# The first expert tile's first chunks computed among the last steps of the token phase, and another order of weight splitting in the small tiles

### Which function is being tuned?

```python
h = tok(x, h0)                      # two stride-2 wavelet low-pass levels: (32, 750, 256) -> (32, 192, 256)
h = h + attn(layernorm(h), ...)     # k = x Wk, r = x Wr, decaying recurrence over time, sigmoid(r) * y, then Wo
h = h + ffn(layernorm(h), ...)      # top 2 of 8 experts per token

def ffn(x):
    logits = x @ router_w + router_b
    scores, idx = top_k(logits, 2); gates = softmax(scores)
    combine = gates put at idx, zero elsewhere
    for e in range(8):
        hid = relu(x @ W1[e] + b1[e])          # 256 -> 1024
        out += (hid @ W2[e] + b2[e]) * combine[..., e]   # 1024 -> 256
```

### Which lines change?

- Buffers: `hid`, `hhi`, `hlo`, `b1` and the accumulators' PSUM banks are now common to both blocks, laid over buffers of the first (`wk`, `wr`, `wseq`, `pp`, `dl`, `xnT`, `kpad`), which are no longer read by then. The first tile's rows are transposed into `kr_ps`, and its `hp` is `conv_ps`.
- In the last drain round but one (pair 15 at its router, pair 14 at its places), PE does `up` of chunks 0 and 1 of the first tile before pair 15's `transpose_2`, and `down` of chunk 0 and `up` of chunk 2 behind its `logits`. ACT's `first_hidden` and DVE's `first_halves` do the matching relu and splits; DVE's split of the rows and one weight piece moves a round ahead.
- The first tile's weights are split in the order of `PIECES`, six of the eight low pieces in the first block and two in the second. The second block leaves out what is already done.
- In a small tile DVE splits the next tile's low weight pieces in another order: none at chunk 5 and none before `x_low` at chunk 6, piece 5 behind it, and pieces 6 and 7 at chunk 7.

```diff
@@ -102,6 +102,8 @@
...
 XS = 3
+UP_AHEAD, DOWN_AHEAD, LOW_AHEAD = 3, 1, 6
+PIECES = (0, 2, 4, 1, 3, 5, 6, 7)
 N_PLACE = 9
@@ -139,9 +141,32 @@
...
+        with ExitStack() as passing:
+            def short(name, shape):
+                return passing.enter_context(nc.sbuf_tensor(name, shape, F32))
+
+            self.wk, self.wr = short("wk", [P, HC, C]), short("wr", [P, HC, C])
+            self.wseq, self.pp, self.dl = short("wseq", [P, SEQ, TP]), short("pp", [P, SEQ, TP]), short("dl", [P, SEQ, T])
+            self.xnT, self.kpad = short("xnT", [P, HC, PAIR_TOK]), short("kpad", [P, 2, SEQ, TP])
+        self.hid = sb("hid", [P, 2, TS])
+        self.hhi, self.hlo = sb("hhi", [P, 4, TS], F32R), sb("hlo", [P, 4, TS], F32R)
+        shared = 2 * HC * C + 2 * SEQ * TP + SEQ * T + HC * PAIR_TOK + 2 * SEQ * TP
+        assert shared >= 10 * TS
+        self.rest_of_shared = sb("rest_of_shared", [P, shared - 10 * TS])
+        self.b1 = sb("b1", [P, 2, FC])
+
+
+        self.conv_ps, self.wo_ps, self.kr_ps = ps("conv_ps", 2), ps("wo_ps", 2), [ps("kr_ps0"), ps("kr_ps1")]
+        self.tp_ps, self.cnt_ps = ps("tp_ps"), ps("cnt_ps")
+        self.hp = [self.conv_ps[:, 512 * n:512 * n + 512] for n in range(2)]
+
         def sem(name):
...
+        self.hp_done, self.hid_done, self.hhi_done, self.hlo_done = sem("hp_done"), sem("hid_done"), sem("hhi_done"), sem("hlo_done")
+        self.b1_done, self.acc_done = sem("b1_done"), sem("acc_done")
         self.idx_ready = sem("idx_ready")
...
@@ -294,7 +313,9 @@
...
         t0 = Tile(-1, 1)
-        xt = [conv_ps[:, 512 * k:512 * k + TS] for k in range(HC)]
+        xt = [kr_ps[k][:, 0:TS] for k in range(HC)]
+        hp, hid, hhi, hlo, b1 = tables.hp, tables.hid, tables.hhi, tables.hlo, tables.b1
+        hp_done, hid_done, hhi_done, hlo_done, b1_done = tables.hp_done, tables.hid_done, tables.hhi_done, tables.hlo_done, tables.b1_done
@@ -540,16 +561,27 @@
...
-            def first_weights(pieces):
+            def first_weights(turns):
                 act.wait_ge(tables.w_in[0], 16)
                 act.wait_ge(conv_done, PAIRS)
-                for k in pieces:
+                for k in [PIECES[n] for n in turns]:
                     act.activation(tables.whi0[:, k * PIECE:(k + 1) * PIECE], tables.raw[:, 0, k * PIECE:(k + 1) * PIECE], ACT.Copy).then_inc(whi_done, 1)
...
                     act.activation(tables.xhi0[:, k, :], xt[k], ACT.Copy).then_inc(xhi_done, 1)
+
+            def first_hidden(c):
+                act.wait_ge(hp_done, c + 1)
+                if c == 0:
+                    act.wait_ge(b1_done, 1)
+                    act.wait_ge(kr_done, 4 * PAIRS)
+                    act.wait_ge(diffs, N_DIFF * PAIRS)
+                    act.wait_ge(exps, N_EXP * PAIRS)
+                if c >= 2:
+                    act.wait_ge(hlo_done, c - 1)
+                act.activation(hid[:, c % 2, :], hp[c % 2], ACT.Relu, bias=b1[:, 0, c:c + 1]).then_inc(hid_done, 1)
@@ -584,10 +616,15 @@
...
                     gate(p4)
+                if not p3:
+                    first_hidden(2)
                 if p1:
...
                     norm_2(p3)
+                if p3 and not p2:
+                    first_hidden(0)
+                    first_hidden(1)
                 if p1:
@@ -604,8 +641,8 @@
...
                 if p2 and not p1:
+                    first_rows()
                     first_weights(range(3, FC))
-                    first_rows()
                 if p2:
@@ -699,12 +736,35 @@
...
             def first_rows():
-                pe.wait_ge(h_taken, PAIRS)
+                pe.wait_ge(kr_taken, 4 * PAIRS)
                 pe.wait_ge(tables.x_in[0], 16 * R)
...
                     last.then_inc(xt_done, 1)
+
+            def first_up(c):
+                if c == 0:
+                    pe.wait_ge(h_taken, PAIRS)
+                    pe.wait_ge(xlo_done, HC)
+                    pe.wait_ge(wlo_done, 2)
+                if c >= 2:
+                    pe.wait_ge(hid_done, c - 1)
+                n = 0
+                for k in range(HC):
+                    at = k * FF + c * P
+                    for w_, x_ in ((tables.whi0, tables.xhi0), (tables.wlo0, tables.xhi0), (tables.whi0, tables.xlo0)):
+                        last = pe.matmul(hp[c % 2], w_[:, at:at + P], x_[:, k, :], start=n == 0, stop=n == 3 * HC - 1)
+                        n += 1
+                last.then_inc(hp_done, 1)
+
+            def first_down():
+                pe.wait_ge(hlo_done, 1)
+                pe.wait_ge(wlo_done, 3)
+                for r in range(R):
+                    for n, (h_, w_) in enumerate(((hhi, tables.whi0), (hhi, tables.wlo0), (hlo, tables.whi0))):
+                        pe.matmul(kr_ps[r // 2][:, (r % 2) * C:(r % 2 + 1) * C], h_[:, 0, r * P:(r + 1) * P], w_[:, W2AT:W2AT + C],
+                                  start=n == 0 and r % 2 == 0, stop=False, skip_group_check=True)
@@ -742,6 +802,9 @@
...
                     ranks(p4)
+                if p3 and not p2:
+                    first_up(0)
+                    first_up(1)
                 if p1:
@@ -751,6 +814,9 @@
...
                     logits(p3)
+                if p3 and not p2:
+                    first_down()
+                    first_up(2)
                 if p2:
@@ -1032,15 +1098,28 @@
...
-            def first_weights(pieces):
-                if 0 in pieces:
+            def first_weights(turns):
+                if 0 in turns:
                     dve.wait_ge(t1_done, HC * PAIRS)
...
                     dve.wait_ge(zeroed, 16 * (FILL + 2))
-                for k in pieces:
-                    a = slice(k * PIECE, (k + 1) * PIECE)
-                    dve.wait_ge(whi_done, k + 1)
+                for n in turns:
+                    a = slice(PIECES[n] * PIECE, (PIECES[n] + 1) * PIECE)
+                    dve.wait_ge(whi_done, n + 1)
                     dve.tensor_tensor(tables.wlo0[:, a], tables.raw[:, 0, a], tables.whi0[:, a].bitcast(F32), ALU.subtract).then_inc(wlo_done, 1)
+
+            def first_bias():
+                dve.wait_ge(tables.w_in[0], 16)
+                dve.tensor_copy(b1[:, 0, :], tables.raw[:, 0, B1AT:WROW]).then_inc(b1_done, 1)
+
+            def first_halves(c):
+                if c == 0:
+                    dve.wait_ge(kr_done, 4 * PAIRS)
+                    dve.wait_ge(exps, N_EXP * PAIRS)
+                dve.wait_ge(hid_done, c + 1)
+                dve.tensor_copy(hhi[:, c, :], hid[:, c, :]).then_inc(hhi_done, 1)
+                dve.wait_ge(hhi_done, c + 1)
+                dve.tensor_tensor(hlo[:, c, :], hid[:, c, :], hhi[:, c, :].bitcast(F32), ALU.subtract).then_inc(hlo_done, 1)
@@ -1220,8 +1299,9 @@
...
                 if p3 and not p2:
-                    first_weights(range(6, FC))
-                    first_rows()
+                    first_halves(0)
+                    first_halves(1)
+                    first_weights(range(4, LOW_AHEAD))
                 if p3:
@@ -1239,7 +1319,9 @@
...
                 if p2 and not p1:
-                    first_weights(range(3, 6))
+                    first_bias()
+                    first_rows()
+                    first_weights(range(3, 4))
                 if p2:
@@ -1326,15 +1408,15 @@
...
+SMALL_ORDER = [(0,), (1,), (2,), (3,), (4,), (), (), (6, 7)]
+
+
 def experts(nc, ew, b2, out, rows, lists, tables):
...
         return ctx.enter_context(nc.sbuf_tensor(name, shape, dt))
-
-    def ps(name):
-        return ctx.enter_context(nc.psum_tensor(name, [P, 512], F32))
@@ -1344,26 +1426,25 @@
-        hhi, hlo = sb("hhi", [P, 4, TS], F32R), sb("hlo", [P, 4, TS], F32R)
+        hid, hhi, hlo = tables.hid, tables.hhi, tables.hlo
-        acc = [[ps(f"acc{s}{i}") for i in range(R // 2)] for s in range(2)]
-        hp = [ps("hp0"), ps("hp1")]
+        acc = [[b[:, 0:512] for b in tables.kr_ps], [tables.wo_ps[:, 512 * n:512 * n + 512] for n in range(2)]]
+        hp, xt = tables.hp, [tables.tp_ps, tables.cnt_ps]
+        hp_done, hid_done, hhi_done, hlo_done = tables.hp_done, tables.hid_done, tables.hhi_done, tables.hlo_done
@@ -1477,12 +1558,13 @@
...
                 for c in range(FC):
-                    act.wait_ge(hp_done, j.at(FC, c + 1))
-                    if c == 0:
-                        act.wait_ge(b1_done, j.at(1, 1))
-                    if p.exists() or c >= 2:
-                        act.wait_ge(hlo_done, j.at(FC, c - 1))
-                    act.activation(hid[:, c % 2, 0:j.r * P], hp[c % 2][:, 0:j.r * P], ACT.Relu, bias=b1[:, j.s, c:c + 1]).then_inc(hid_done, 1)
+                    if not j.first() or c >= UP_AHEAD:
+                        act.wait_ge(hp_done, j.at(FC, c + 1))
+                        if c == 0:
+                            act.wait_ge(b1_done, j.at(1, 1))
+                        if p.exists() or c >= 2:
+                            act.wait_ge(hlo_done, j.at(FC, c - 1))
```

(63 more changed lines are left out.)

### What does the profiler show before the change?

The page is one execution under the profiler, slowest core; times in us unless marked ns, Lnnn a source line. Parts: engine busy times, 40 slices in busy tenths (PEclk is TensorE's granted clock), DMA queues, the critical chain, the costliest instruction groups (busy, mean ns, idle before and its releaser), DMA issues.

```text
span 999.7 us, 17999 instructions
## 1 busy us (share of the span) xinstructions
PE 904.7 (90%) x5742; PEld 770.9 (77%) x5742; DVE 795.7 (80%) x2036; ACT 607.7 (61%) x1166; POOL 567.7 (57%) x463
## 2 busy tenths in 40 slices
PE   5789889888874699999999999999999999999995
PEld 3466556556553599999999999989999999998995
DVE  2699899999999687777877877787787787778773
ACT  2698888888876355555655655565565555465552
POOL 1113556577765636565755765675574676467633
PEclk8999899999996699999999999999999999999998
DMA  9625353465213145554645664475465566557532
GB/s 315 220 96 159 99 164 128 128 198 177 83 51 130 49 148 170 154 149 129 148 130 146 204 162 122 133 215 151 128 147 147 147 192 147 122 139 227 136 37 32
DMA packets 73266, 143.92 MB, mean 144 GB/s; under 512 B 9069, under 2 KB 62430, under 8 KB 69242
## 3 DMA queue, kind: packets, MB, share of 16 engines
q0 software_dynamic: 31136, 99.92, 37.3%
q1 hardware_dynamic: 42074, 43.30, 13.5%
HBM read 111.36 MB, written 31.83 MB: 143 GB/s over the span
## 4 chain that ended last, share of the span: by engine, by line
PE 59%; DVE 4%; issue 1%; POOL 1%; ACT 0%; DMA 0%; DVEq 0%; POOLq 0%
PE hp L1520 29%; PE acc L1532 28%; PE xt L1507 2%; DVE wlo L1566 1%; DVE hhi L1796 1%; DVE ysum L1606 1%; DVE xlo L1570 1%; POOL out_rows L1445 0%; DMA out_rows<-yout,dest 0%; POOL out_rows L1453 0%; DVE hlo L1798 0%; ACT hid L1485 0%; ACT yout L1475 0%; DVEq L1569 0%; DVEq L1601 0%
## 5 line engine op out<-in xcount | busy, mean ns | idle before, releaser
L1485 ACT ACTIVATE hid<-hp,b 128x512 f32<-128x512 f32 (+1 forms) x248 | 159.1, 641 | 300.6 <-PE hp L1520 300.6
L1532 PE MATMUL acc<-whi,hhi 128*128 128x256 f32 x876 | 245.5, 280 | 0.0
L1532 PE MATMUL acc<-wlo,hhi 128*128 128x256 f32 x876 | 245.2, 280 | 0.0
L1532 PE MATMUL acc<-whi,hlo 128*128 128x256 f32 x876 | 245.1, 280 | 0.0
L1796 DVE CAST hhi<-hid 128x512 fp32r<-128x512 f32 (+1 forms) x240 | 102.5, 427 | 135.8 <-ACT hid L1485 135.8
L1445 POOL DMA_INDIRECT out_rows<-yout,dest x108 | 181.0, 1676 | 44.6 <-issue 43.0
L1520 PE MATMUL hp<-xhi,whi 128*128 128x512 f32 (+1 forms) x496 | 186.2, 375 | 9.1 <-DVE xlo L1570 5.8
L165 POOL DMA_INDIRECT expert_lists<-tokens,slots x96 | 138.5, 1443 | 83.7 <-DVE slots L1078 55.0
L1520 PE MATMUL hp<-xlo,whi 128*128 128x512 f32 (+1 forms) x496 | 183.8, 371 | 0.0
L1520 PE MATMUL hp<-xhi,wlo 128*128 128x512 f32 (+1 forms) x496 | 183.2, 369 | 0.0
L1532 PEld LDWEIGHTS acc<-wlo,hhi 128*128 128x128 f32 x876 | 165.4, 189 | 8.5
(11 more groups left out here) (217 smaller groups left out, 1416.1 us busy)
## 6 DMA issues: line engine op xcount, KB each, us to landing
frames<-in_x SPq DMA_DIRECT2D x32, 512.0 KB, 5.7
frames<-in_x SPq DMA_DIRECT2D x32, 256.0 KB, 6.3
token_rows<-xs SPq DMA_DIRECT2D x16, 388.5 KB, 4.4
out_rows<-h SPq DMA_DIRECT2D x16, 384.0 KB, 2.7
expert_lists<-setup SPq DMA_DIRECT2D x12, 280.0 KB
h<-token_rows,tile_tid POOLq DMA_INDIRECT x110, 5.6
out_rows<-yout,dest POOLq DMA_INDIRECT x110, 4.0
expert_lists<-tokens,slots POOLq DMA_INDIRECT x96
```

The lines of the kernel that those rows point to most:

```text
L1485: act.activation(hid[:, c % 2, 0:j.r * P], hp[c % 2][:, 0:j.r * P], ACT.Relu, bias=b1[:, j.s, c:c + 1]).then_inc(hid_done, 1)
L1532: last = pe.matmul(acc_of(j, r), h_[:, c % 4, r * P:(r + 1) * P], w_[j.s][:, at:at + C], start=c == 0 and n == 0 and (r % 2 == 0 or j.last ...
```

### What were the times without the change?

| | before |
|---|---|
| time, median of 3 runs | 998.52 us (997.31 to 1000.79) |
| time of the profiled execution | 1001.46 us |
| span in its profile | 999.7 us |
| PE busy | 904.7 us (90%) |
| PEld busy | 770.9 us (77%) |
| DVE busy | 795.7 us (80%) |
| ACT busy | 607.7 us (61%) |
| POOL busy | 567.7 us (57%) |
| mean granted TensorE clock | 0.958 of full speed |

### What did the forecast say?

From about 340 us on PE was taken as the bound; before, at the seam, PE waits on the last pair's chain through ACT and DVE. 998.5 - 5.5 (seam) - 4.5 (small tiles) = 988.5 us, range 984.5 to 994.

### Faster or slower?

The edit saved 0.7% of the run time.

The kernel with the change takes 992.77 us (median of 10 runs, 991.71 to 993.74), against 999.71 us for the kernel before (10 runs, 997.31 to 1000.96). The ratio is 0.993, 95% interval 0.992 to 0.994: 6.9 us faster, clear of noise and less than the 10 us forecast, with the time inside the stated range.

The account below looks back on a forecast made before the run.

Parts of the forecast that it names:

- The small tiles' term: In the small tiles, fewer weight splits ahead of the next tile's low rows remove most of PE's 5.8 us wait: about 4.5 us.
- The seam's term: At the seam of the two blocks, work moved off PE behind it into pauses ahead gains about 5.5 us net.
- the clock stays up: Before the seam, two ups may run fast and keep the clock up; 2.7 us of logits shrink by about 1 us.
- a slower end that the prediction described: Seam: clock stays half, ups overrun pause, last ranks held back 2.4 us, first tile gives nothing back: about 1002 us.
- a stall of 1 to 2 us at the second or third down: In the first tile DVE becomes the limit, so PE stalls 1 to 2 us at the second or third down.

### Why was the prediction right in direction and range, and its gain too large by 3 us?

The forecast was 988.5 us, 10 us less than 998.5 us, from two gains: 5.5 us at the seam, where the token block ends and the expert block starts, and 4.5 us in the small expert tiles. Measured were 6.9 us (999.71 to 992.77 us), and 8.0 us between the two traces at the start of the last tile. The time came out 4.3 us above the forecast, of which 1.2 us are the kernel before itself, which took 999.71 us and not 998.5.

**Main cause.** The new order in the small tiles brings the most. With it alone the kernel took 993.1 us against 1001.21 us before (ratio 0.9917, 0.9901 to 0.9934), and the traces show 7.40 us gained from the start of tile 1 to that of tile 30, the last. The work moved ahead of the barrier brings 4.62 us by the start of tile 1 in the pair of traces; over nine traces, counted from a common event just ahead of the seam, it is 3.7 to 4.7 us. The buffers' new addresses in SBUF take back 4.04 us: that is what the kernel before lost over the same tiles when nothing but these buffers was moved (1005.83 against 1001.21 us, ratio 1.0039, 1.0025 to 1.0054). From tile 1 to the last tile the two parts measured one at a time add up: 7.40 - 4.04 = 3.36 us, against 3.34 us (4.62 to 7.96) in the trace of the whole change.

**What the sum left out.** The prediction added up moved work and removed waits, and had no term for the new buffer declarations. They put the hidden rows where the second set of weights had been, and matmuls of unchanged shape then run at another pace: away from the small tiles, odd big tiles (which use the second set of weights) take 22.33 instead of 22.00 us and even ones 23.16 instead of 23.33 us. In the odd tiles the slower ones are the `down` matmuls, from hidden rows to output, with 119.7 instead of 116.3 ns from one start to the next. PSUM banks are not it (put back, the lengths stayed). Shifts of 128 bytes and of 1,920 bytes are not it (0.03 and 0.04 us), nor is the place of the second weights (at their new addresses, with the hidden rows still behind them, 21.97 us). Of ten kernels traced, the five with the longer odd tiles, and only these, have the hidden rows below the second weights. In the Trainium skill, page "SBUF — State Buffer", section "SBUF: two separate sides", TensorE is said never to wait for another engine's port, and no term is given for where a buffer lies in a partition. The lengths measured here depend on it all the same, by 1.5% of a tile. Why is open: in the even tiles `up` matmuls whose operands had not moved went faster by 4.5 ns each, so the matmul's own addresses can't be all of it, and the hidden rows alone at the low place were not tried.

**The small tiles' term was right in mechanism and too small.** The prediction took 5.8 us in five waits for the next tile's low rows, at most 1.2 us each, and counted 4.5 us of it. Measured were 1.2 us at each of six small tiles, 7.4 us in all. The sixth wait, 1.1 us, stood in the same list under "issue" instead of under its releaser, and nothing had to be deducted: the pieces of weight splitting that were put off cost the next tile nothing (21.63 us in both). Half a microsecond of the 7.4 stands in no listed wait.

**The seam's term was nearly right, by errors that cancel.** 5.5 us were forecast, 4.62 measured (3.7 to 4.7 by the count above).
- Forecast: the clock stays up once the first two ups (a chunk's matmuls from rows to hidden rows) follow the long projection, so the last pair's chain gets faster. It held that far: the two ups ran from 322.27 to 325.6 us, the logits behind them took 2.03 us instead of 2.73 us, and the last choice was ready at 333.83 us, where PE had waited for it until 334.82 us before. Then PE was half idle (2.51 us busy of 5), and the first down and the third up, from 330.81 to 336.08 us, ran at a granted clock of 0.50.
- So half of the way to a slower end that the prediction described came true: the last ranks were ready to run at 333.83 us and began at 336.08 us, 2.25 us late, where it had put 2.4 us. The first matmul behind the barrier came 1.33 us later than before. With these two pieces left behind the barrier it passed 1.7 us sooner, yet tile 1 began 1.3 us later. Their price is lower than what they bring.
- Forecast: a stall of 1 to 2 us at the second or third down, because DVE has the table first. PE was busy there without a pause; the stall is one of 0.8 us at the other end of the tile, where DVE was just done with the second tile's low rows.
- The first tile from its first matmul behind the barrier to the second tile's took 23.47 us before (337.33 to 360.80) and 17.52 us after (338.66 to 356.18): 5.95 us less. Taking off the 1.33 us by which the barrier was late leaves 4.62 us.

**Luck.** The small tiles' term was 2.9 us too low, the seam's 0.9 us too high, and the missing term for the addresses is 4.0 us. The first of these covers most of the last, and the range holds only by that: with the small tiles' gain as forecast the time would have been about 995.7 us (an estimate, 992.77 + 2.9), above the range's end at 994.

### What carries over to other kernels?

Look at how long unchanged, repeated units of work take (here one expert tile) before and after a change. A step in them, however small, adds up over the loop. Here such a step, in tiles whose schedule was unchanged, was what led to the buffers. When a change makes buffers common to two stages, their addresses move; move the buffers alone in the old kernel to price that before crediting or blaming the schedule. Compare the mean times of single groups of matmuls as well: they say which ones changed pace. When an engine has waits of the same kind at every turn of a loop, count also the ones that the profile lists under "issue".

### What did the runs show of the hardware?

- Moving buffers in SBUF changed the pace of matmuls that are otherwise the same. In odd big tiles (from tile 5 on, away from the small ones) the lengths were 22.00 us in the old layout and 22.33 us in the new, in even ones 23.33 and 23.16 us, with a granted clock of 1.00 and no listed wait in either. The odd tiles lost it in their `down` matmuls (116.3 to 119.7 ns from start to start); the even ones gained most of it in `up` matmuls whose operands stayed in place (232.4 to 227.9 ns). These tiles repeat to about 0.02 us within a run and between runs of one layout.
- Another choice of PSUM banks for the accumulators, the hidden products and the transposes changed no tile's length by more than 0.02 us.
- The granted clock fell to half within a stretch in which PE still had work: PE was busy 2.51 us of the 5 from 325 to 330 us, with no idle stretch above 1.47 us and a mean granted clock of 0.97, and the 5.3 us of matmuls from 330.81 us on ran at 0.50. Rows at full clock put the same work at about 2.8 us (an estimate: 12 matmuls of a down at 0.12 us and six of an up at 0.23 us), so this pause on PE was filled at about twice the price. That the thin work ahead of it let the clock fall is likely and not shown by a run of its own.
